# Padding every TensorE product of 32, 48 or 96 rows to 128 rows

**Trace summary.** The page is one execution under the profiler, slowest core; times in us unless marked ns, Lnnn a source line. Parts: engine busy times, 40 slices in busy tenths (PEclk is TensorE's granted clock), DMA queues, the critical chain, the costliest instruction groups (busy, mean ns, idle before and its releaser), DMA issues. The chain is left out here.

```text
span 5003.4 us, 90378 instructions
## 1 busy us (share of the span) xinstructions
PE 4420.9 (88%) x31444; PEld 3496.6 (70%) x31444; DVE 3277.9 (66%) x7389; ACT 2748.1 (55%) x5407; POOL 881.5 (18%) x713
## 2 busy tenths in 40 slices
PE   2799999999999999999999999999999999977994
PEld 1577777777777777777777777777777777765673
DVE  5777777776776776767777777677777767743011
ACT  2566665665655665656666666566566656622220
POOL 3111111111111111111111111111111111111002
PEclk8799999999998998989999999899899989988997
DMA  3000100010000100100000000100010001053222
GB/s 130 7 12 11 19 13 11 12 19 10 12 12 18 14 12 11 17 13 13 11 12 18 12 12 12 19 13 11 11 19 13 11 9 19 13 164 103 92 85 80
DMA packets 496222, 138.29 MB, mean 28 GB/s; under 512 B 419872, under 2 KB 480800, under 8 KB 495360
## 3 DMA queue, kind: packets, MB, share of 16 engines
q1 hardware_dynamic: 484992, 114.09, 11.1%
q0 software_dynamic: 4608, 12.59, 0.8%
q10 hardware_dynamic: 6272, 6.29, 0.4%
HBM read 76.17 MB, written 56.32 MB: 26 GB/s over the span
## 5 line engine op out<-in xcount | busy, mean ns | idle before, releaser
L849 DVE SCALAR_TENSOR_TENSOR cv<-raw,cw,cv 128x512 f32<-128x512 f32 x1386 | 1133.1, 822 | 34.0 <-ACT cv L736 1.4
L567 PE MATMUL pj<-xnT,w_h 128*128 (+1 forms) x1848 | 901.8, 618 | 109.1 <-ACT cv L736 104.1
L735 ACT COPY raw<-pj 128x512 f32<-128x512 f32 x462 | 273.6, 592 | 709.9 <-PE pj L567 700.8
L567 PEld LDWEIGHTS pj<-xnT,w_h 128*128 128x128 f32 x1848 | 327.3, 194 | 412.1 <-issue 267.2
L1010 DVE SCALAR_TENSOR_TENSOR xs<-tb,sm,xs 96x128 f32<-96x128 f32 x512 | 138.4, 339 | 596.9 <-PE tb L663 596.9
L748 ACT ACTIVATE xs<-pj,sm 96x128 f32<-96x128 f32 x1024 | 288.4, 365 | 213.0 <-PE pj L571 213.0
L1038 POOL TENSOR_TENSOR edx<-edx,qmask 96x512 f32<-96x512 f32 x66 | 83.4, 1264 | 1667.8 <-ACT edx L724 1647.7
L744 ACT ACTIVATE kd<-pj,sm 96x128 f32<-96x128 f32 x1024 | 289.1, 365 | 87.7 <-PE pj L571 87.7
L736 ACT ACTIVATE cv<-pj,cw 128x512 f32<-128x512 f32 x462 | 318.1, 689 | 0.0
L567 PE MATMUL pj<-xnT,w_g 128*128 x256 | 198.0, 918 | 113.2 <-ACT edx L724 113.2
L1050 POOL TENSOR_TENSOR og<-rt,gate 128x512 f32<-128x512 f32 x65 | 105.0, 1616 | 997.5 <-DVE rt L858 522.1
(11 more groups left out here) (275 smaller groups left out, 9577.6 us busy)
## 6 DMA issues: line engine op xcount, KB each, us to landing
o_dram<-og SPq DMA_DIRECT2D x64, 256.0 KB, 3.5
o_in<-o_dram SPq DMA_DIRECT2D x64, 256.0 KB, 4.9
zd_dram<-zl SPq DMA_DIRECT2D x65, 144.0 KB, 2.2
ud_dram<-up SPq DMA_DIRECT2D x520, 9.0 KB
zt<-zd_dram SPq DMA_DIRECT2D x520, 9.0 KB
w1s<-in_L_ffn_w SPq DMA_DIRECT2D x8, 1024.0 KB, 6.3
w2s<-in_L_ffn_w SPq DMA_DIRECT2D x8, 1024.0 KB, 9.9
w_h<-in_w_heads SPq DMA_DIRECT2D x9, 896.0 KB, 5.1
```

Source lines behind the costliest of these rows:

```text
L567: mm = pe.matmul(bank, w, src, start=(h2 == 0), stop=(h2 == KD_ - 1))
L735: act.copy(raw[:, tile, :, CS - 1:], bank)
L849: dve.scalar_tensor_tensor(out=cv[:, tile, :, :], in0=raw[:, tile, :, i:i + C], scalar=cw[:, tile, i:i + 1], in1=cv[:, tile, :, :], op0=AL ...
```

**Timings so far.**

| | before |
|---|---|
| median of 3 runs | 5016.23 us (4988.15 to 5021.03) |
| profiled execution, its own time | 5005.16 us |
| its span in the profile | 5003.4 us |
| TensorE busy, matmul / weight load | 4420.9 us (88%) / 3496.6 us (70%) |
| VectorE busy | 3277.9 us (66%) |
| ScalarE busy | 2748.1 us (55%) |
| GpSimd busy | 881.5 us (18%) |
| mean granted clock of TensorE | 0.914 |

**Task.**

```python
def step(S, inp):
    qt, kt, vt, bt, gt = inp
    S = S * jnp.exp(gt)[..., None, None]
    for i in range(nh):                      # nh = 3
        ki, vi, bi = (kt[:, :, i], vt[:, :, i], bt[:, :, i])
        kS = jnp.einsum('bhd,bhde->bhe', ki, S)
        S = S + bi[..., None, None] * (ki[..., None] * (vi - kS)[:, :, None, :])
    o = jnp.einsum('bhd,bhde->bhe', qt, S)
    return (S, o)
...
_, o = jax.lax.scan(step, S0, xs)            # 16 sequences of 256 tokens, 8 heads of 128
```

**Modification.** Operands with fewer than 128 partitions (`suf3`, `gtri`, `yc`, `yt`, `zt`, `p2`, `upc`, `kd`, and the rows 96 to 127 of `up`) get 128. In each product at least one of the two operands holds zeros in the further rows, written once ahead of the loop; the products then name all 128 rows. The writers inside the loop write the same rows as before. The operands that the transposes read stay at 96 rows. The product with the right-hand sides reads all of `xs`, so it waits for the ScalarE copies that fill its rows 96 to 127 also for its first two groups.

```diff
@@ -70,7 +70,7 @@
             t["keep"] = sb("keep", [P, IT + 2])
             t["start"] = sb("start", [P, IT + 2])
             t["tri"] = sb("tri", [C, C])
-            t["suf3"] = sb("suf3", [C, P])
+            t["suf3"] = sb("suf3", [P, P])
             t["ones"] = sb("ones", [P, P])
             t["one_d"] = sb("one_d", [P, P])
             t["qmask"] = sb("qmask", [R, C])
@@ -219,8 +219,9 @@
             sel(t["tri"][:, :], [[1, C]], 0, -1, ALU.is_ge)
             step(pool.memset(tri3[:, :], 1.0))
             sel(tri3[:, :], [[1, R]], 0, -NH, ALU.is_ge)
-            step(pool.memset(t["suf3"][:, :], 1.0))
-            sel(t["suf3"][:, 0:R], [[-1, R]], 0, NH, ALU.is_gt)
+            step(pool.memset(t["suf3"][:, :], 0.0))
+            step(pool.memset(t["suf3"][0:C, :], 1.0))
+            sel(t["suf3"][0:C, 0:R], [[-1, R]], 0, NH, ALU.is_gt)
             step(pool.memset(t["qmask"][:, :], 1.0))
             sel(t["qmask"][:, :], [[NH, C]], NH - 1, -1, ALU.is_ge)
             step(pool.memset(t["lmask"][:, :, :], 1.0))
@@ -401,18 +402,18 @@
         cv = sb("cv", [P, TT, B, C])
         kq = sb("kq", [P, 2, B, P])
         vq = sb("vq", [P, 2, B, R])
-        gtri = sb("gtri", [C, B, C])
+        gtri = sb("gtri", [P, B, C])
         edx = sb("edx", [P, B, P])
         sdn = sb("sdn", [P, 2, B])
         sdec = sb("sdec", [P, B])
         up = sb("up", [P, 2, B, P])
-        zt = sb("zt", [R, B, R])
-        yc = sb("yc", [R // 2, B, R])
-        yt = sb("yt", [R, B, R])
-        p2 = sb("p2", [R, B, R // 2])
-        upc = sb("upc", [R, B, R // 2])
+        zt = sb("zt", [P, B, R])
+        yc = sb("yc", [P, B, R])
+        yt = sb("yt", [P, B, R])
+        p2 = sb("p2", [P, B, R // 2])
+        upc = sb("upc", [P, B, R // 2])
         state = sb("state", [P, B, HD])
-        kd = sb("kd", [R, B, HD])
+        kd = sb("kd", [P, B, HD])
         xs = sb("xs", [P, B, HD])
         gate = sb("gate", [P, CB])
         osq = sb("osq", [P, CB])
@@ -442,7 +443,7 @@
             "item", "item_out", "kkp", "qs", "p2", "zn", "ytt", "ks", "x",
             "o", "su", "rms", "small", "up", "upq", "sdec", "p2m", "zadd", "r", "state", "halo", "conv", "rr",
             "t1", "sn", "y", "xo", "silu", "osq", "oqs", "rt", "gtri", "qm", "diag", "qsq",
-            "og", "stored", "passed", "sp_passed", "gate", "ud", "ul", "lane", "lanes", "zd", "zc", "zl", "p2l", "yl", "upc")}
+            "og", "stored", "passed", "sp_passed", "gate", "ud", "ul", "lane", "lanes", "zd", "zc", "zl", "p2l", "yl", "upc", "pad", "gpad")}
         S["w"], S["wc"], S["wg"] = head["loaded"], head["loaded_c"], head["loaded_g"]
         NSM = 7
         NCV = (CS - 1) * TT
@@ -558,7 +559,7 @@
                     pe.wait_ge(S["gtri"], n + 1)
                     mm = pe.matmul(bank, t["suf3"][:, :], gtri[:, :, :], start=True, stop=True)
                 elif kind == "s":
-                    mm = pe.matmul(bank[:, 0:B], t["ones"][0:C, :], gtri[:, :, C - 1], start=True, stop=True)
+                    mm = pe.matmul(bank[:, 0:B], t["ones"][:, :], gtri[:, :, C - 1], start=True, stop=True)
                 elif kind in "cg":
                     m = n if kind == "c" else it
                     for h2 in range(KD_):
@@ -582,6 +583,7 @@
                     mm.then_inc(S["kkp"], 1)
                     yield g
 
+            pe.wait_ge(S["pad"], 1)
             pe.wait_ge(S["w"], 16)
             for n in range(2):
                 for k, (kind, a) in enumerate(FIRST):
@@ -623,7 +625,7 @@
                             pe.wait_ge(S["zadd"], NY * it + 2 * lev + g - 1)
                         for j in range(8):
                             b = 8 * g + j
-                            lhs = up[0:R, u, b, 0:R] if lev > 0 else upc[:, b, :]
+                            lhs = up[:, u, b, 0:R] if lev > 0 else upc[:, b, :]
                             mm = pe.matmul(GW[g][0:R if lev > 0 else R // 2, j * R // 2:(j + 1) * R // 2], lhs,
                                            lo_hi(zt, lev, 0)[:, b], start=True, stop=True)
                         mm.then_inc(S["p2"], 1)
@@ -642,7 +644,7 @@
                             elif lev > 0:
                                 lhs, rhs = yt[:, b, :], p2[:, b, :]
                             else:
-                                lhs, rhs = yc[:, b, :], p2[0:R // 2, b, :]
+                                lhs, rhs = yc[:, b, :], p2[:, b, :]
                             mm = pe.matmul(GW[g][0:R // 2 if last else R, j * R // 2:(j + 1) * R // 2], lhs, rhs,
                                            start=True, stop=True)
                         mm.then_inc(S["zn"], 1)
@@ -654,7 +656,7 @@
                                 pe.wait_ge(S["t1"], it + 1)
                             for j in range(8):
                                 mm = pe.transpose(GT[g][0:R, j // 4, (j % 4) * P:(j % 4) * P + R],
-                                                  zt[:, 8 * g + j, :], ident[0:R, 0:R])
+                                                  zt[0:R, 8 * g + j, :], ident[0:R, 0:R])
                             mm.then_inc(S["ytt"], 1)
                 pe.wait_ge(S["y"], NY * (it + 1))
                 for g in range(4):
@@ -667,11 +669,10 @@
                     if g == 0:
                         pe.wait_ge(S["yl"], 2 * (it + 1))
                     pe.wait_ge(S["r"], 4 * it + g + 1)
-                    if g >= 2:
-                        pe.wait_ge(S["qs"], 4 * it + g - 1)
+                    pe.wait_ge(S["qs"], 4 * it + g + 1)
                     for j in range(4):
                         b = 4 * g + j
-                        mm = pe.matmul(XB[g][0:R, j * HD:(j + 1) * HD], yt[:, b, :], xs[0:R, b, :],
+                        mm = pe.matmul(XB[g][0:R, j * HD:(j + 1) * HD], yt[:, b, :], xs[:, b, :],
                                        start=True, stop=True)
                     mm.then_inc(S["x"], 1)
                 pe.wait_ge(S["qs"], 4 * (it + 1))
@@ -688,7 +689,7 @@
                 def updates(g):
                     for j in range(4):
                         b = 4 * g + j
-                        mm = pe.matmul(SUB[g][:, j * HD:(j + 1) * HD], kd[:, b, :], xs[0:R, b, :],
+                        mm = pe.matmul(SUB[g][:, j * HD:(j + 1) * HD], kd[:, b, :], xs[:, b, :],
                                        start=True, stop=True)
                     mm.then_inc(S["su"], 1)
 
@@ -741,7 +742,7 @@
 
                     for j in range(4):
                         b = 4 * a + j
-                        ins = act.mul(kd[:, b, :], bank[0:R, j * HD:(j + 1) * HD], sm[:, u, 3, b:b + 1])
+                        ins = act.mul(kd[0:R, b, :], bank[0:R, j * HD:(j + 1) * HD], sm[:, u, 3, b:b + 1])
                 else:
                     for j in range(4):
                         b = 4 * a + j
@@ -790,7 +791,7 @@
                     if last:
                         for g in range(2):
                             act.wait_ge(S["p2"], NL2 * it + 2 * lev + g + 1)
-                            act.copy(p2[:, 8 * g:8 * g + 8, :],
+                            act.copy(p2[0:R, 8 * g:8 * g + 8, :],
                                      GW[g][0:R, 0:4 * R].rearrange("p (j c) -> p j c", j=8)).then_inc(S["p2l"], 1)
                     stream(SLOTS[lev][0])
                     if last:
@@ -804,7 +805,7 @@
                         for g in range(2):
 
                             act.wait_ge(S["ytt"], NY * it + 2 * lev + g + 1)
-                            act.copy(yt[:, 8 * g:8 * g + 8, :],
+                            act.copy(yt[0:R, 8 * g:8 * g + 8, :],
                                      GT[g][0:R, :, :].rearrange("p k (j r) -> p (k j) r", r=P)[:, :, 0:R]
                                      ).then_inc(S["y"], 1)
                 for g in range(4):
@@ -961,6 +962,11 @@
             dve.wait_ge(S["lane"], 1)
             dve.memset(zl[:, 0, 0:144:13], 1.0).then_inc(S["lane"], 1)
             dve.wait_ge(S["lane"], 2)
+            dve.memset(up[R:, :, :, 0:R], 0.0)
+            dve.memset(p2[:, :, :], 0.0)
+            dve.memset(yt[R:, :, :], 0.0)
+            dve.memset(upc[R:, :, :], 0.0)
+            dve.memset(kd[R:, :, :], 0.0).then_inc(S["pad"], 1)
             dve.memset(o_ps, 0.0)
             dve.memset(rt[:, :], 1.0).then_inc(S["rt"], 1)
             dve.memset(state[:, :, :], 0.0).then_inc(S["state"], 4)
@@ -994,7 +1000,7 @@
                     for g in range(2):
                         dve.wait_ge(S["zn"], NL2 * it + 2 * lev + g + 1)
                         w = BASE << lev
-                        dst = lo_hi(zt, lev, 0)[:, 8 * g:8 * g + 8]
+                        dst = lo_hi(zt[0:R], lev, 0)[:, 8 * g:8 * g + 8]
                         dve.tensor_tensor(
                             dst, dst, GW[g][0:R, 0:4 * R].rearrange("p (j m w) -> p j m w", j=8, w=w),
                             ALU.subtract).then_inc(S["zadd"], 1)
@@ -1028,7 +1034,7 @@
         @block.gpsimd
         def _(pool):
             def make_gtri(n):
```

(10 more changed lines are left out.)

**After the run.** Change in run time: -4.9%.

| | before | after |
|---|---|---|
| median of the runs | 5014.03 us (4 runs, 4988.15 to 5021.03) | 4763.57 us (4 runs, 4763.25 to 4773.05) |
| ratio | | 0.9514, 95% interval 0.9478 to 0.9550 |
| span of the profiled execution | 5003.4 us | 4761.5 us |
| TensorE busy | 4420.9 us | 4158.2 us |
| VectorE busy | 3277.9 us | 3282.3 us |

What follows compares the result with a forecast made beforehand. TensorE was taken to pace the 64 iterations, at half clock about 16% of the time. About 180 us plus 10 us gained, less 10 to 20 us stalls and 8 us memsets, gave about 165 us less: 4850 us, range 4770 to 5030 us.

Steps and rivals of the forecast that it cites:

- the padding costs TensorE nothing: All padded products: at full clock no duration changes, since a pair of records costs what its columns cost, not its rows.
- rows keep the clock up: At the 48-row products: rows seem to count as activity for the clock, so 128 rows should hold it there.
- The first term: Behind the 48-row products: about 50 us of low clock in nine iterations, half won, 2.8 us per iteration, about 180 us.
- perhaps 10 us for fewer falls elsewhere: Outside the 48-row products: fewer falls of the clock there would save perhaps another 10 us.
- padding hardly fills the idle ahead of it: Before the gate projection: the clock falls after an idle of 1.8 us, which padding hardly fills.
- the 90 us: All low clock in the nine iterations read; about 50 us of it was put to the 48-row products.
- the two places named: Where the clock fell: at the end of or right after the 48-row products, and after the idle before the gate projection.
- never fell in the 96-row products of the same width: In the nine iterations the clock read 1.00 in these products, so rows seemed to count as activity.
- The expected give-back: Taken off the gain: 10 to 20 us for stalls VectorE and ScalarE take over, 8 us for memsets before the loop.
- The strongest case against: The clock follows streamed columns or non-zero data, not rows; no gain then, and the time is 5025 us.
- small price for the new memsets and waits: If rows do not count, only memsets and the earlier wait on copies ahead of the 96-row solves remain: 5025 us.

**Why the prediction was right in direction and short in size.**

The main cause is the clock of TensorE, the engine that sets the pace. In the attention loop of the kernel before, 623 of 4120 us ran at 1.2 GHz instead of 2.4, and the engine was at work in 614 us of that; with all products at 128 rows it was 109 of 3873 us. Half of the 514 us is 257 us, and the profiled kernel became 242 us shorter. The forecast was 4850 us in a range of 4770 to 5030 us; the median of 4763.57 us lies 6 us under that, and the measured ratio of 0.9514, applied to the 5016.23 us that stood before the forecast, gives 4772 us, just inside.

- That the padding costs TensorE nothing was right. Sixteen records of the former 48-row product took 1.40 us with 128 rows and 1.39 us with 48.
- That rows keep the clock up was right, and shown by single edits. With only the 48-row product padded to 128 rows, the half clock behind it fell from 327 to 20 us; with 96 rows there it was 109 us. At least one operand is zero in every added row, so the clock is not held by arithmetic on non-zero data. Which operand's rows count, the loaded weights' or the streamed one's, was not tested, as both were padded together.
- The page "TensorE: Matmul & The Clock Gate" of the Trainium skill, section "What's actually happening", describes a gate on how busy the engine has been lately. The trace agrees that a fall follows an idle before the gate projection (1.77 us before the change, 1.93 us after). It adds that the clock also fell without an idle: all six stays in the state update of the kernel before began 14 us into work without a gap, amid 96-row products, and with 128 rows there were none.
- The first term, 180 us for the place behind the 48-row product, was about right as a reading of the kernel before: 327 us of half clock are 163 us.
- The term that failed was "perhaps 10 us for fewer falls elsewhere". It measured about 96 us. Most of it, 65 us, came from the gate projection, of which the forecast said that padding hardly fills the idle ahead of it. The idle did not shrink, yet the half clock there went from 235 us in 59 stays to 105 us in 31, so the idle alone does not hold the clock down. The other 31 us came from the state update, which had 61 us at half clock before and none after. In the nine iterations read for the forecast a stay there was passed over: it was among the 90 us, but belonged to neither of the two places named, and no term was made of it.
- Single edits bear this out. With the solves and state updates padded beside the 48-row product, the state update went from 163 to 0 us; with the products of the doubling padded as well, the gate went from 255 us in 58 stays to 102 us in 30, and the kernel from 4838.02 to 4758.89 us.
- The reading that the clock "never fell in the 96-row products of the same width" holds for the whole loop before: no stay begins in them. But that does not make 96 rows enough. The former 48-row product at 96 rows still led to 28 stays at half clock, against 6 at 128 rows, and in the state update the clock fell amid products of 96 rows.
- The expected give-back was right in size. Stalls of other kinds came to 10 us (the loop without its half-clock share went from 3809 to 3819 us), and the loop's first mean-square product started 4.5 us later, for which 8 us had been put down.
- The strongest case against, that rows do not count, did not come true. Its small price for the new memsets and waits fits: the kernel that pads the 32-row products alone, with all of these in place, took 0.26% more than the kernel before, with an interval from 0.09% less to 0.61% more, so no cost can be told from none. The same kernel shows that memsets and waits did not bring the gain.
- The 32-row products add nothing: with them left at 32 rows the kernel took 4758.89 us.

Padding one group at a time gave much less than half, a ratio of 0.990 for the 48-row product and 0.990 for the 96-row products, against 0.956 for the two together. The counts show where the rest went: with the 48-row product alone padded, the state update rose from 6 stays to 21 (61 to 163 us at half clock) and the gate from 59 to 63 (235 to 269 us). So falls turn up elsewhere when one weak stretch is mended. What decides where they land was not tested. Nor was it tested why the rows of the doubling decide how often the clock falls at the gate; its last two groups of products stand just ahead of the idle there.

**What to carry to other kernels.**

Read the granted clock in short stretches beside TensorE's busy time: a busy engine at 0.5 is a loss that no busy share shows. Where short products with few rows stand in such a stretch, naming all 128 rows, with zeros in one operand, costs no TensorE time and may hold the clock. Pad every weak stretch of the loop together before judging it, since one alone can give a quarter of the sum, and count what lies at half clock over the whole loop, not over a few iterations. A fall that follows an idle may depend on rows as well, as the one at the gate did.

**What the runs showed of the hardware beyond what was expected.**

- The effect of rows is graded: 50, 28 and 6 stays at half clock behind the same product with 48, 96 and 128 rows (the neighbouring products at 96). All kernels with 48 rows there had 50 to 56 stays, all with 128 rows 0 to 6.
- Zeros do the job of data: the added rows have a zero in at least one operand, and the stays behind the product fell from 50 to 6 with them.
- The clock can fall without an idle: in the state update it fell 14 us into work without a gap, in 6 of 63 iterations of the kernel before and in 21 with the 48-row product alone padded.
- Once down behind the 48-row product, the clock could stay down for 14 us of unbroken work in which only transposes had fewer than 128 rows (0.51 over 14 us with the 96-row products padded and the 48-row one not).
- The changed kernel fell into a regular pattern: its stays at half clock lay 122.9 us, two iterations, apart, nearly all at the gate projection. Its runs also vary less, 4763.25 to 4773.05 us against 4988.15 to 5021.03 us before.
